# Value products of sparse attention: four heads of a group per key block instead of two and two

**Profile.** The page is one execution under the profiler, slowest core; times in us unless marked ns, Lnnn a source line. Parts: engine busy times, 40 slices in busy tenths (PEclk is TensorE's granted clock), DMA queues, the critical chain, the costliest instruction groups (busy, mean ns, idle before and its releaser), DMA issues.

```text
span 1781.3 us, 23223 instructions
## 1 busy us (share of the span) xinstructions
PE 1522.5 (85%) x7240; PEld 944.3 (53%) x7280; DVE 1265.5 (71%) x2670; ACT 870.1 (49%) x1486; POOL 691.8 (39%) x645
## 2 busy tenths in 40 slices
PE   3469888978987987988888898797499999999997
PEld 2244564554464455455446446445366666666665
DVE  5977877778777886776878786523667767777674
ACT  3223654663483474465357347246344455445443
POOL 3022353262253244325226325324345444544444
PEclk8579999989998998998999999898699999999999
DMA  3000000000000000000000002000000000000000
GB/s 129 1 1 1 1 1 1 1 1 0 0 0 1 0 0 1 0 0 1 0 0 0 1 1 94 0 1 1 3 1 7 6 1 6 6 1 6 6 7 6
DMA packets 4475, 13.03 MB, mean 7 GB/s; under 512 B 892, under 2 KB 1548, under 8 KB 3748
## 3 DMA queue, kind: packets, MB, share of 16 engines
q1 hardware_dynamic: 4388, 12.08, 1.8%
HBM read 9.99 MB, written 2.10 MB: 7 GB/s over the span
## 4 chain that ended last, share of the span: by engine, by line
PE 57%; DVE 16%; issue 13%; POOL 8%; ACT 4%; DMA 1%; SPq 0%; DVEq 0%; POOLq 0%; ACTq 0%
PE V L1240 8%; PE S L1106 6%; PE S L1108 5%; PE S L1107 5%; PE V L1106 4%; PE S L1227 4%; DVE nm L795 4%; PE S L1228 4%; PE S L1201 3%; POOL h_lo L383 3%; POOL q_m L349 3%; PE S L1200 3%; PE V L1108 3%; PE V L1107 3%; PE M L1448 2%
## 5 line engine op out<-in xcount | busy, mean ns | idle before, releaser
L416 POOL TENSOR_TENSOR h_lo<-hs_sb,h_hi 128x512 fp32r<-128x512 f32 x168 | 218.0, 1298 | 269.6 <-ACT h_hi L622 263.4
L485 ACT ACTIVATE scratch<-S 128x1024 f32<-128x1024 f32 (+3 forms) x256 | 178.6, 704 | 275.0 <-PE S L1228 271.1
L795 DVE TENSOR_REDUCE nm<-S 128x2 f32<-128x256 f32 (+3 forms) x256 | 202.3, 821 | 71.0 <-PE S L1201 57.7
L346 POOL TENSOR_TENSOR q_m<-q_g,sm 128x512 fp32r<-128x512 f32 x64 | 71.5, 1118 | 452.3 <-DVE q_g L788 245.7
L1045 DVE TENSOR_TENSOR gu_sb<-sg_sb,S 128x512 f32<-128x512 f32 x168 | 115.0, 684 | 131.1 <-PE S L1108 89.1
L1201 PE MATMUL S<-k_g,q_m 128*128 128x384 f32 (+3 forms) x512 | 199.3, 475 | 5.8 <-DVE nm L795 5.8
L1228 PE MATMUL S<-q_m,k_g 128*128 128x256 f32 (+3 forms) x512 | 187.9, 430 | 10.7 <-POOL q_m L349 10.7
L383 POOL TENSOR_TENSOR h_lo<-scratch,h_hi 128x512 fp32r<-128x512 f32 x128 | 168.3, 1323 | 71.4 <-ACT scratch L534 68.3
L1200 PE MATMUL S<-bad,nbig 128*128 128x128 bf16 (+3 forms) x488 | 157.0, 334 | 41.6 <-DVE nm L795 27.2
L614 ACT ACTIVATE sg_sb<-S 128x512 f32<-128x512 f32 x168 | 100.3, 597 | 169.0 <-PE S L1108 166.7
L1240 PE MATMUL V<-scratch,v_aug 128*32 128x512 f32 (+3 forms) x1024 | 171.7, 445 | 0.0
(11 more groups left out here) (246 smaller groups left out, 3490.4 us busy)
## 6 DMA issues: line engine op xcount, KB each, us to landing
x_all<-in_x SPq DMA_DIRECT2D x8, 256.0 KB, 2.5
scratch<-in_w SPq DMA_DIRECT2D x2, 1024.0 KB, 6.5
out<-yout SPq DMA_DIRECT2D x8, 256.0 KB, 2.0
stage<-in_gate SPq DMA_DIRECT2D x1, 1344.0 KB, 5.6
stage<-in_up SPq DMA_DIRECT2D x1, 1344.0 KB, 8.5
stage<-in_down SPq DMA_DIRECT2D x1, 1344.0 KB, 11.3
scratch<-in_proj SPq DMA_DIRECT2D x1, 898.0 KB, 4.9
tri<-in_cmask SPq DMA_DIRECT2D x1, 128.0 KB
```

Of the source, the lines that this page charges most:

```text
L416: nc.gpsimd.tensor_tensor(h2_lo[:, r, :], hs_sb[:, r, :], h2_hi[:, r, :].bitcast(F32), ALU.subtract).then_inc(lo2_ready.sem, 1)
L485: nc.scalar.activation(probs[:, e % 4, :, 0:w], S[:, 2 * p:2 * p + 2, 0:w], ACT.Exp, scale=SCALE)\
L795: nc.vector.tensor_reduce(nm[:, g, i, 2 * p:2 * p + 2], S[:, 2 * p:2 * p + 2, 0:n_i], AX.X, ALU.max, negate=True).then_inc(max_done.sem, 1)
```

**Timings so far.**

| what | value |
|---|---|
| time, median of 3 runs | 1783.89 us (1781.58 to 1784.07) |
| span of the profiled execution | 1781.3 us |
| its mean granted TensorE clock | 0.923 |
| PE busy | 1522.5 us (85%), 7240 instructions |
| VectorE (DVE) busy | 1265.5 us (71%) |
| ScalarE (ACT) busy | 870.1 us (49%) |
| GpSimd (POOL) busy | 691.8 us (39%) |
| value products, line 1240 | 1024 instructions, 171.7 us busy, 445 ns mean of one |
| chain that ended last | PE 57%, DVE 16%, issue 13%, POOL 8%, ACT 4% |
| its largest line | PE V L1240, 8% |

**Reference program.**

```python
idx_scores = einsum('bth,bths->bts', wI, relu(einsum('bthd,bsd->bths', qI, kI)))
idx_scores = where(causal, idx_scores, NEG)
_, topi = top_k(idx_scores, 64)
mask = (one-hot of topi) & causal
scores = where(mask, einsum('bhtd,bhsd->bhts', q, k) / sqrt(8), NEG)
attn = softmax(scores)
ao = einsum('bhts,bhsd->bhtd', attn, v)      # the value products
x = x + ao @ wo
...                                          # gate, experts, norms, second mixture
```

**Patch.** The value products of a key block are issued as one run of four heads, behind both score steps of the next key block, and signal once per key block instead of once per step. The waits on that signal follow. The transpose of the maxima stays behind the scores of key block 0, and their spread stands behind the values of key block 1.

```diff
-        exp_ps, exp_ready, av_done = sig("exp_ps", NEXP), sig("exp_ready", NEXP), sig("av_done", NEXP)
+        exp_ps, exp_ready, av_done = sig("exp_ps", NEXP), sig("exp_ready", NEXP), sig("av_done", G * NT)
...
                         if e >= 4:
-                            act.wait_ge(av_done.sem, av_done.at(b, e - 3))
+                            act.wait_ge(av_done.sem, av_done.at(b, e // 2 - 1))
...
             def group_out(b, g):
-                act.wait_ge(av_done.sem, av_done.at(b, NSTEP * (g + 1)))
+                act.wait_ge(av_done.sem, av_done.at(b, NT * (g + 1)))
...
-            def values(b, g, j, p):
-                e = number(g, j, p)
+            def values(b, g, j):
                 w = T - P * j
-                pe.wait_ge(exp_ready.sem, exp_ready.at(b, e + 1))
-                if g >= 1 and j == 0 and p == 0:
+                pe.wait_ge(exp_ready.sem, exp_ready.at(b, number(g, j, 1) + 1))
+                if g >= 1 and j == 0:
                     pe.wait_ge(oT_ready.sem, oT_ready.at(b, g))
-                for a in range(2):
-                    r = 2 * p + a
+                for r in range(R):
                     last = nc.tensor.matmul(V[32 * r:32 * r + 32, 0, P * j:T], v_aug[:, j, R * g + r, :],
-                                            probs[:, e % 4, a, 0:w], start=(j == 0), stop=(j == NT - 1),
-                                            tile_position=(0, 32 * r))
+                                            probs[:, number(g, j, r // 2) % 4, r % 2, 0:w], start=(j == 0),
+                                            stop=(j == NT - 1), tile_position=(0, 32 * r))
                 last.then_inc(av_done.sem, 1)
 
             def soft_scores(b, g):
                 pe.wait_ge(qm_ready.sem, qm_ready.at(b, QM["shifted", g]))
-                jp = [(j, p) for j in range(NT) for p in range(2)]
-                for n in range(NSTEP + 2):
-                    if n < NSTEP:
-                        scores(b, g, *jp[n])
-                    if n >= 2:
-                        values(b, g, *jp[n - 2])
-                    if g < G - 1:
-                        if n == 1:
-                            shift_transpose(b, g + 1)
-                        elif n == 5:
-                            shift_spread(b, g + 1)
+                for j in range(NT):
+                    scores(b, g, j, 0)
+                    scores(b, g, j, 1)
+                    if j == 0 and g < G - 1:
+                        shift_transpose(b, g + 1)
+                    if j >= 1:
+                        values(b, g, j - 1)
+                    if j == 2 and g < G - 1:
+                        shift_spread(b, g + 1)
+                values(b, g, NT - 1)
```

**Forecast.** TensorE was taken as the chain almost without a break inside softmax scores; 2.3 + 1.7 + 3.3 = 7.3 us in seven sequences and about 9 in the last, some 60, say 57 after handshakes, gave 1727 us, from 1711 to 1748.

**Outcome.** Change in run time: -2.4%.

The kernel takes 1740.17 us (median of four runs, 1735.55 to 1740.88) against 1783.73 us before (median of four as well): ratio 0.9755, 95% interval 0.9741 to 0.9768, so 43.6 us less. The profiled execution is the shortest of the four (1735.55 us), so its trace shows some 4 us more gain than the median.

What follows compares the result with a forecast made beforehand.

Steps and rivals of the forecast that it cites:

- The price of the removed runs: Softmax scores on TensorE: each group loses one run of 0.98, 0.77 and 0.56 us, 2.31 us, or 9.24 us per sequence.
- four heads would share the array: Value products: heads sit in different array columns, so four side by side should take about as long as two.
- The 3 us set aside for handshakes: Whole kernel: some 60 us of gain less a little for handshakes, say 57.
- ScalarE's exponentials keep ahead of the coarser runs: Softmax scores: ScalarE's exponentials stay ahead of TensorE's coarser runs, with at most a few tenths lost.
- Group 0 keeps its full 2.3 us: First group of a sequence: its 2.3 us enter the 7.3 us per sequence with nothing given back to VectorE.
- Groups 1 to 3 give back part to VectorE: VectorE follows by about 1.7 of 2.3 us in group 1, some 3.3 of 4.6 in groups 2 and 3.
- What lies behind attention moves along unchanged: The stretch after attention in each sequence should move along unchanged; no size was given.

**Why the prediction was right in its mechanism and missed part of the size.**

The prediction was 1727 us, in a range of 1711 to 1748 us; measured were 1740.17 us. Faster was right; the gain, forecast at 57 us, was 13 us smaller. Two losses that the sum did not hold pushed the time into the upper part of the range; groups 2 and 3 kept more than was forecast and offset a part of them, which is luck.

**Main cause.** The value products of two heads use two of the four 32-column groups of the array. Issued as one run, four heads stream side by side: a run of 512 columns took 1.06 us for four heads, where each run of two had taken 1.05 us. The busy time of the value products fell from 171.7 to 92.5 us. With heads 2 and 3 put on the columns of heads 0 and 1, with the same order and signals, the kernel took 1770.6 us: 30.4 of the 43.6 us hang on the columns. The other 12.4 us (1783.0 us for the kernel before beside that run, less 1770.6) stayed with two column groups; they belong to the new order, with one run per key block and half the signals. The Trainium skill, page "TensorEngine Tiling (Array Packing)", section "Tiling Modes", says that different tiles can execute in parallel; the trace agrees, with four instructions of the line in flight. The same section says that changing the tiling mode drains the engine. The 0.4 us per group that the new order saves would fit that; no run here separates a drain from the saved signals or from other costs of a change of matmul.

**The price of the removed runs** was 2.31 us per group of four heads, one run each of 512, 384 and 256 columns. In sequence 3 (of 0 to 7) the stages with the softmax scores and value products became shorter by 2.34, 2.36, 2.37 and 2.19 us. That step was right, as was the reading that four heads would share the array. The 3 us set aside for handshakes are shown by no row.

**ScalarE's exponentials keep ahead of the coarser runs.** Right: all waits of TensorE for the exponentials are 2.0 us in the whole span, against 1.6 us before.

**Group 0 keeps its full 2.3 us.** This step was wrong: it kept 0.36 us in sequence 3. The 2.3 us were taken over without a look at what VectorE does there. In group 0 VectorE also normalises the sequence before (four instructions of line 829), after its top-64 rounds. Before the change it idled 0.75 us ahead of its shift by the maxima and 1.37 us ahead of the group's own normalisation, 2.1 us in all, and 2.3 us were taken from TensorE. At the same time GpSimd's work, released by the last scores of the group, moved over line 829 and stretched its four instructions together from 1.11 to 2.59 us. Nearly all of VectorE's lateness is this stretch, by an estimate from the rows: the group's normalisation began at 560.15 us, and 1.48 us earlier it would have come 0.1 us behind the transposes that it reads, which ended at 558.57 us. No run took the stretch away and left the work where it was.

Behind group 0 TensorE writes the scores from which VectorE takes the maxima of group 2. That stage took 8.84 instead of 6.40 us in sequence 3. So the group gave 2.34 us in its softmax stage and 0.46 us in TensorE's wait for GpSimd behind it (0.16 us, 0.62 before), less 2.44 us: 0.36 us. In sequence 5, with the clock at full speed in that stage, it took 7.72 us; so about 1.3 us of the loss are VectorE's lateness, and the other 1.1 us are clock. In sequence 3 TensorE waited 1.47 us for a maximum, and from 562.9 us it was granted half speed. The wait alone does not explain the fall: in sequence 5 it is 1.47 us too, and the clock stayed at full speed. Windows of that stage (start and end, length; busy time and instructions of PE, PEld, DVE, ACT, POOL; granted clock, 1.00 for 2.4 GHz and 0.50 for 1.2 GHz; DMA share; GB/s), three of sequence 3 and the whole stage of sequence 5:

```profile
558.73:562.90 4.17, 2.40 (x19) 1.81 (x20) 3.56 (x8) 0.00 (x0) 3.39 (x4) 1.00 0.00 0
562.90:566.40 3.50, 3.50 (x11) 1.69 (x10) 2.09 (x3) 0.00 (x0) 0.00 (x0) 0.51 0.00 0
566.40:567.57 1.17, 1.17 (x5) 0.41 (x4) 0.89 (x1) 0.00 (x0) 0.00 (x0) 1.00 0.00 0
...
845.33:853.05 7.72, 5.61 (x32) 3.24 (x32) 6.44 (x11) 0.00 (x0) 3.39 (x4) 1.00 0.00 0
```

With VectorE's normalisation of the sequence before moved to the end of group 3 the stage was back at 6.40 us and the kernel at 1724.82 us; the same move without the change brought only 1780.81 us against 1783.01. One instruction of line 829 took 745 ns in the median and up to 1140 ns in the changed kernel, where GpSimd works beside most of them, and 335 to 346 ns with the move, where GpSimd is idle. The Trainium skill, page "SBUF — State Buffer", section "Who interferes with whom", says that VectorE and GpSimd share one pair of ports, and that an instruction of VectorE in a two-port mode, which a tensor_scalar like line 829 can enter, is blocked while GpSimd holds the pair. The stretch fits that; that line 829 ran in such a mode is not shown.

**Groups 1 to 3 give back part to VectorE.** Right in kind. In sequence 3 group 1 kept 2.36 - 0.83 = 1.53 us (1.7 forecast; the 0.83 us are the longer stage of scores for the maxima behind it). Groups 2 and 3 kept 2.37 + 2.19 - 0.44 = 4.12 us (3.3 forecast, too careful); the 0.44 us are the later start of group 3's scores, 0.33 us of them a wait for GpSimd that was not there before.

**What lies behind attention moves along unchanged.** This step was wrong. In sequences 2 to 4 that stretch became 2.3 to 2.4 us longer, with the same work. TensorE idles there while it waits for VectorE and GpSimd, and its clock falls to half. That happened before, too, but in sequence 3 the mean clock of the first 35 us went from 0.90 to 0.80, by half-speed stretches that last longer at the same two places. In the kernel before this mean is 0.90 in each of sequences 0 to 6; in the changed one it is 0.85 in the first two, 0.80 in sequences 2 to 4 and 0.90 in the next two. With products that nobody reads put into these idle times the clock stayed at 1.00, the stretch of sequence 3 was 57.41 instead of 59.66 us, and the kernel took 1727.4 us; the same products in the kernel before brought no gain (1784.84 us). Sequence 5 bears it out without any edit: its half-speed stretches there did not grow, and the stretch behind attention became longer by no more than 0.5 us. Why the half-speed stretches come out longer in sequences 2 to 4 of the changed kernel, when the idle times ahead of them did not grow (in sequence 3 1.35 and 1.63 us before the gate in both kernels, 3.23 instead of 3.84 us before the third expert sum), was not settled. In sequence 3 they begin 0.7 us sooner after the end of attention than before the change, in sequence 5 they do not.

So the sum failed in two terms: group 0, taken at its full price, and the clock, not in the sum at all. Both show most in sequences 2 to 4, which became some 3.5 us shorter each where 7.3 us were forecast; sequence 0 gained 7.3 us, and attention of the last one 9.6 us where about 9 were forecast. With VectorE's work moved in both kernels the change gains 56.0 us, with the added products in both 57.4 us. That these come near to the forecast 57 us does not bear out its sum: in each of them a part of the other loss still stands.

**What to carry to other kernels.**

Matrix products that use a quarter of the array's columns belong next to each other in the instruction stream, one for each column group; here the score products that stood between two runs kept the runs from overlapping. When a stage on the busiest engine is shortened, look in every group, not in a typical one, at what the next engine does there and how much slack it has, and at which third engine is released earlier and may now run beside it. And price the clock: here longer half-speed stretches in five of the eight sequences went with a loss of 12.8 us beside a gain of 43.6, and they are found in windows of the granted clock.

**What the runs showed of the hardware that was not expected.**

- Two runs of two heads, with score products between them, cost more than one run of four heads on two column groups: 171.7 against 156.4 us of busy time over 512 products.
- Four f32 instructions of VectorE of 128 x 128 took 2.59 us beside GpSimd's f32 work and 1.11 us with no more than 0.1 us of it beside them.
- Added matrix products in idle times of TensorE shortened a kernel by 12.8 us, while the granted clock of that stretch stayed at 2.4 GHz; in the kernel before, with half as much half-speed time in that stretch (7 of 35 us against 14, from the mean clocks of 0.90 and 0.80), the same products won nothing.
